# First layer's scores: high and low part of the scaled row in PSUM, in two halves

### What does this kernel compute?

```python
h = jnp.maximum(_layernorm(x, axis=-1), 0.0)
for hd in range(4):
    hw = h * W[hd]                  # (3125, 128)
    s_src = hw @ a[hd, :128]        # the scores of a node, two sides
    s_dst = hw @ a[hd, 128:]
    logits = s_src[src] + s_dst[dst]
    e = jnp.exp(jax.nn.leaky_relu(logits, 0.2))
```

### Which lines change?

`hh_h` in SBUF goes. A tile `part` of four PSUM banks takes half a row (1600 of 3200) of the high part, and then, in place, of the low part. `errors(k)` works through the row in two halves, each with both sides: mask, two multiply-adds per side, subtraction, two multiply-adds per side. `hh` itself is no longer overwritten. `error_made` is counted up in the second half alone.

```diff
--- before.py
+++ after.py
@@ -448,7 +448,9 @@
     with ExitStack() as stack:
         c = Ctx(nc, stack, "once")
         ah, al = c.sb("ah", [P, heads, 2]), c.sb("al", [P, heads, 2])
-        turned_h, hh, hh_h = (c.sb(n, [P, NP])[:, :] for n in ("turned_h", "hh", "hh_h"))
+        turned_h, hh = (c.sb(n, [P, NP])[:, :] for n in ("turned_h", "hh"))
+        HALF = NP // 2
+        part = c.ps("part", (P, 4 * 512))[:, 0:HALF]
         p_rows, e_rows = c.sb("p_rows", [P, 2, 2, NP]), c.sb("e_rows", [P, 2, NP])
         p, e = c.sb("p", [P, 2, NB, D]), c.sb("e", [P, 2, NB, D])
         acc, s, t, u = (c.sb(n, [P, 2, NB, LANES])[:, :, :, :] for n in ("acc", "s", "t", "u"))
@@ -544,21 +546,24 @@
             def errors(k):
 
                 dve.wait_ge(scaled, k + 1)
-                step(dve.tensor_scalar(hh_h.bitcast(I32), hh.bitcast(I32), HIGH_BITS, None, ALU.bitwise_and))
-                for side in range(2):
-                    es = e_rows[:, side, :]
-                    high, low = ah[:, k, side:side + 1], al[:, k, side:side + 1]
-                    if k >= 1:
-                        dve.wait_ge(turned, strips_done("e", k - 1, side))
-                    dve.wait_ge(product_made, 2 * k + side + 1)
-                    step(dve.scalar_tensor_tensor(es, hh_h, high, p_rows[:, k % 2, side, :], ALU.mult, ALU.subtract))
-                    step(dve.scalar_tensor_tensor(es, hh_h, low, es, ALU.mult, ALU.add))
-                    if side == 0:
-                        dve.wait_ge(product_made, 2 * k + 2)
-                        step(dve.tensor_tensor(hh, hh, hh_h, ALU.subtract))
-                    step(dve.scalar_tensor_tensor(es, hh, high, es, ALU.mult, ALU.add))
-                    step(dve.scalar_tensor_tensor(es, hh, low, es, ALU.mult, ALU.add))
-                    dve.sem_inc(error_made, 1)
+                for half in range(2):
+                    at = slice(half * HALF, (half + 1) * HALF)
+                    step(dve.tensor_scalar(part.bitcast(I32), hh[:, at].bitcast(I32), HIGH_BITS, None, ALU.bitwise_and))
+                    for side in range(2):
+                        es = e_rows[:, side, at]
+                        if half == 0 and k >= 1:
+                            dve.wait_ge(turned, strips_done("e", k - 1, side))
+                        if half == 0:
+                            dve.wait_ge(product_made, 2 * k + side + 1)
+                        step(dve.scalar_tensor_tensor(es, part, ah[:, k, side:side + 1], p_rows[:, k % 2, side, at], ALU.mult, ALU.subtract))
+                        step(dve.scalar_tensor_tensor(es, part, al[:, k, side:side + 1], es, ALU.mult, ALU.add))
+                    step(dve.tensor_tensor(part, hh[:, at], part, ALU.subtract))
+                    for side in range(2):
+                        es = e_rows[:, side, at]
+                        step(dve.scalar_tensor_tensor(es, part, ah[:, k, side:side + 1], es, ALU.mult, ALU.add))
+                        step(dve.scalar_tensor_tensor(es, part, al[:, k, side:side + 1], es, ALU.mult, ALU.add))
+                        if half == 1:
+                            dve.sem_inc(error_made, 1)
 
             def sums(k):
                 dve.wait_ge(taken, STRIPS * (4 * k + 5))
```

### What does the profiler show before the change?

One profiled execution on the slowest core, in us unless ns is written; L12 is line 12 of the kernel. 1 busy time (PEld: TensorE's weight loads), 2 busy tenths in 40 slices (PEclk: granted clock), 3 DMA queues, 4 the chain that ended last, 5 costly groups with the idle time before them and its releaser, 6 DMA issues. The chain is left out here.

```text
span 4722.7 us, 47275 instructions
## 1 busy us (share of the span) xinstructions
PE 1606.8 (34%) x10711; PEld 925.9 (20%) x10711; DVE 2838.8 (60%) x4778; ACT 1636.9 (35%) x4317; POOL 2025.3 (43%) x1847
## 2 busy tenths in 40 slices
PE   3170211100000000001765342132222169899989
PEld 2150211000000000000221110021111159444444
DVE  5856499831577778997554333547877867422131
ACT  1340211100456567500766343214444455111010
POOL 0056666555777760003555555247777641000000
PEclk6585555555555555555567666665555579999999
DMA  3000000002766660000222222148888635778846
GB/s 129 14 20 1 3 1 1 1 1 87 199 185 182 185 163 0 0 0 25 45 62 71 63 64 62 39 149 257 257 261 261 202 108 162 276 242 273 276 161 203
DMA packets 215387, 553.44 MB, mean 117 GB/s; under 512 B 46177, under 2 KB 112411, under 8 KB 214404
## 3 DMA queue, kind: packets, MB, share of 16 engines
q0 software_dynamic: 99984, 272.83, 21.0%
q1 hardware_dynamic: 115188, 278.18, 17.3%
HBM read 485.70 MB, written 65.20 MB: 117 GB/s over the span
## 5 line engine op out<-in xcount | busy, mean ns | idle before, releaser
L912 POOL DMA_INDIRECT table<-edges_record,edges_place x391 | 487.2, 1246 | 291.5 <-DMA table<-edges_record,edges_place 183.5
L2707 PE MATMUL fourth_bank<-fourth_tile,fourth_z 128*128 128x512 f16 (+1 forms) x2800 | 560.0, 361 | 19.7 <-DVEq L2868 10.1
L1187 POOL DMA_INDIRECT blend_got<-rec,blend_slot x416 | 400.9, 964 | 370.4 <-DMA blend_got<-rec,blend_slot 256.8
L2069 POOL DMA_INDIRECT heads_got<-rec,heads_slot x416 | 476.9, 1146 | 134.5 <-issue 126.5
L1623 POOL DMA_INDIRECT sum_got<-rec,sum_slot x416 | 457.7, 1100 | 143.4 <-issue 122.6
L247 PE MATMUL blend_count<-blend_mov,blend_stat 128*128 x980 | 340.7, 443 | 359.1 <-DVE blend_mov L1239 261.2
L1697 DVE TENSOR_TENSOR rounds_y<-rounds_y,sum_got 128x516 f32 x416 | 290.9, 699 | 115.1 <-DVE rounds_y L1697 31.0
L203 PE MATMUL edges_p_key<-kept_ident,edges_key_row 128*128 128x128 f32 x4 | 1.1, 428 | 1022.4 <-DVEq L170 1022.4
L2707 PEld LDWEIGHTS fourth_bank<-fourth_tile,fourth_z 128*128 128x128 f16 x2800 | 261.7, 99 | 311.8 <-issue 15.3
L1239 DVE TENSOR_SCALAR blend_mov<-built_iota_low,built_low 128x800 f16 x490 | 218.8, 448 | 172.2 <-PE blend_count L247 99.9
L2158 DVE TENSOR_TENSOR heads_got<-heads_got,heads_factor 128x390 f32<-128x390 f32 x416 | 232.0, 558 | 110.0 <-issue 100.5
(11 more groups left out here) (666 smaller groups left out, 4383.1 us busy)
## 6 DMA issues: line engine op xcount, KB each, us to landing
fourth_tile<-cs SPq DMA_DIRECT2D x100, 800.0 KB, 4.4
fourth_tile<-ct SPq DMA_DIRECT2D x100, 800.0 KB, 4.3
ct<-blend_cst SPq DMA_DIRECT2D x20, 1000.0 KB, 4.3
heads_counts<-ct SPq DMA_DIRECT2D x25, 800.0 KB, 7.8
cs<-heads_flipped SPq DMA_DIRECT2D x25, 800.0 KB, 5.5
attend_cnt<-ct SPq DMA_DIRECT2D x50, 256.0 KB, 2.9
sort_low_wide<-low SPq DMA_DIRECT2D x4, 3136.0 KB
attend_cnt<-ct SPq DMA_DIRECT2D x25, 288.0 KB, 4.0
```

The costliest lines, as they stand in the source:

```text
L912: pool.indirect_dma_start(table, bass.IndirectOffsetOnAxis(ap=K["place"][0:lanes, t:t + 1], axis=0), K["record"][0:lanes, t, :], None).the ...
L1187: pool.indirect_dma_start(got[:, buf, r, :], None, rec_dram, bass.IndirectOffsetOnAxis(ap=slot[:, t:t + 1], axis=0)).then_inc(gathered[t % ...
L2069: pool.indirect_dma_start(got[:, buf, r, :], None, rec_dram, bass.IndirectOffsetOnAxis(ap=slot[:, t:t + 1], axis=0)).then_inc(gathered[buf ...
L2707: last = pe.matmul(bank[m][:, 0:w], z2[s % 2][:, k, part, :], tile[:, n % RING, at:at + w], start=(k == 0 and part == 0), stop=(k == NB - ...
```

### How fast was the old version?

| what | value |
|---|---|
| time, median of 3 runs | 4722.79 us (4718.27 to 4734.42) |
| profiled execution: time / span | 4724.44 us / 4722.7 us |
| busy over the span | PE 1606.8 us (34%), DVE 2838.8 (60%), ACT 1636.9 (35%), POOL 2025.3 (43%) |
| the block of `scores_once` in the span | about 518 to 1089 us |
| L912 over the whole kernel | 391 indirect DMAs, 487.2 us busy, mean 1246 ns |

### Faster or slower?

New time over old: 0.9851, so faster.

| what | before | after |
|---|---|---|
| time, median | 4723.33 us (4714.59 to 4734.42, 8 runs) | 4652.19 us (4647.74 to 4661.7, 7 runs) |
| ratio | | 0.9851, 95% interval 0.9838 to 0.9864 |
| profiled execution: time / span | 4724.44 / 4722.7 us | 4643.59 / 4641.9 us |
| DVE busy, whole kernel | 2838.8 us | 2852.3 us |
| POOL busy, whole kernel | 2025.3 us | 1940.6 us |

What follows compares the result with a forecast made beforehand. GpSimd's scatters were taken to bound the block of the scores, before and after, with VectorE's growth inside its slack. At most 75 us gone, about 5 kept by the AND: 4723 - 70 = 4653; predicted 4655 us, range 4640 to 4695.

Steps and rivals of the forecast that it cites:

- VectorE doesn't end the stage, it has 103 us of slack: Block of the scores: GpSimd's 289 scatters end last, VectorE waits 103.39 us, so its own time matters only beyond that.
- GpSimd needs 289 x 1.69 + 8 = 496 us instead of 571, 75 us less, of which the mask keeps 5: Scatters of the block: freed beside errors, at most 75 us gone; the AND, still reading SBUF, keeps about 5 us.
- VectorE grows by 8 to 15 us in operations and 5 us in waits: VectorE in the block: ten more operations per head and a slower AND, 8 to 15 us; later side 0, 5 us.
- A held scatter ends just as the operation beside it ends: Errors: a scatter takes 3.3 us instead of 0.97, ending as a 3.55 us VectorE operation over two SBUF operands ends.
- The other side, that any long operation holds GpSimd: Errors: any long VectorE operation holds GpSimd, so more, longer ones block it some 12 us more: 4735 us; slower 0.05.

### Why was the prediction right?

The main cause: in the block of the scores GpSimd's 289 scatters end last, and an errors operation of VectorE that reads both tensors from SBUF holds a scatter until it is over. With one operand in PSUM the scatters go at their free pace: 86 of them in 141 us of errors instead of 42, the last starts 74.3 us earlier, and the kernel went from 4723.33 to 4652.19 us, against 4655 predicted. That it is the operand's place, and neither the halves nor the new order, is shown by two kernels. With the tile put back into SBUF and nothing else undone, scatters took 1.62 us beside operations of 1.89 us and 45 us of the 74 were lost again. With the whole row in PSUM and operations of 3.55 us as before, the scatters took 0.97 us and the last one started at 1007.7 us, as after the change. Every run kept the new order of the sides, so what that order does by itself isn't shown; together with the halves, but without PSUM, it brought 29 us.

Point by point:

- *VectorE doesn't end the stage, it has 103 us of slack.* Right. The slack paid for VectorE's longer work and for GpSimd's gain: 103.4 - 74.3 - 19.7 = 9.4 us, the wait that is left in the trace.
- *GpSimd needs 289 x 1.69 + 8 = 496 us instead of 571, 75 us less, of which the mask keeps 5.* The 75 were right (74.3 measured at the block's end, 71.1 in the medians). The 5 were mis-sized: the mask held nothing once it wrote to PSUM. Before, at twice the pace (1.83 us for 3200 elements, both ends in SBUF), it did hold. A scatter that started 0.61 us into one mask ended 0.83 us after it, before the next operation began at 568.03 us:

```profile
564.93 1.93 DVE L547 TENSOR_SCALAR once_hh_h<-once_hh 128x3200 int32<-128x3200 int32 x1 [3.09 <-ACT once_hh L504]
565.54 2.15 POOL L912 DMA_INDIRECT table<-edges_record,edges_place  x1 [0.30 <-issue]
```

After, the mask reads one operand as before but takes 1.83 us for 1600 elements, and the six scatters that started beside it took 0.97 us. Whether the output in PSUM or the lost pace frees the scatter isn't separated by any run.
- *VectorE grows by 8 to 15 us in operations and 5 us in waits.* The sum of about 20 was right, the split was not quite. The first operation of VectorE in the block moved by 0.36 us and the last by 19.7, so 19.3 us were added. Per head the operations grew by 4.1 us, 16.4 in all: 1.8 for the mask, which lost its double pace, the rest for the fixed part of ten more operations. The later side 0 and the other waits cost about 3 us net (among them waits of 5.24 instead of 3.09 us for the scaled row and one of 1.72 us for turned strips).
- *A held scatter ends just as the operation beside it ends.* Loosely read. It ends 0.8 us after the next operation has begun (679.79 + 3.29 = 683.08 against 682.27 in the kernel before):

```profile
679.79 3.29 POOL L912 DMA_INDIRECT table<-edges_record,edges_place  x1 [0.30 <-issue]
682.27 3.55 DVE L555 SCALAR_TENSOR_TENSOR once_e_rows<-once_hh_h,once_al,once_e_rows 128x3200 f32<-128x3200 f32 x1
```

The reading that fits is that it is held at one early point, passes in the gap, and finishes beside the next operation. That is why shorter operations help too: with the tile in SBUF the block closed 29 us earlier than before when the row was worked in halves, and 52 us when it was worked in quarters.
- *The other side, that any long operation holds GpSimd.* Refuted by the row of 3200 in PSUM.

The Trainium skill, GPSIMD Engine Reference, Specifications, says that GpSimd shares its SBUF interfaces with VectorE, with contention for operations in a 2-port mode or with two SBUF inputs. The runs agree: beside the multiply-adds with two SBUF operands a scatter took 3.28 us, beside the mask at double pace up to 2.50 us, and 0.97 us beside both with PSUM in them. That the mask's double pace is the 2-port mode is a reading. What inside the scatter needs the port isn't shown by any run here.

### What carries over to other kernels?

Where GpSimd issues indirect DMAs beside VectorE, look at the duration of one DMA_INDIRECT by stretch: 0.97 us free against 3.3 us beside operations with two SBUF operands was worth 74 us, and the cost appeared only as VectorE's wait for the block, long after the operations that caused it. Free banks of PSUM for one operand remove it, at the price of a mask at half pace and, where the row has to be split to fit, some 0.2 us for every further operation; where no bank is free, shorter operations give gaps and bring part of it (29 us with halves, 52 us with quarters). Check first which engine closes the block: the change lives off VectorE's slack, and only 9 us of it are left.

### What did the runs show of the hardware?

- A scatter seems to need only one passage. Held, it takes the rest of the operation's time and then 0.8 us, whatever the length: 3.28 us beside operations of 3.55 us, 1.62 us beside 1.89 us. One that started up to 0.08 us into an errors operation with two SBUF operands, or in its last 0.15 us, took 0.97 us. So beside operations of 1.9 us or more about one scatter goes out for each.
- The short operations of the sums, 0.58 us with both operands in SBUF, hold a scatter in the same way. In the kernel before, one that started 0.10 us into such an operation took 1.32 us, one at 0.27 us 1.15 us:

```profile
910.24 0.58 DVE L320 TENSOR_TENSOR once_s<-once_p,once_acc 128x400 f32<-128x400 f32 x1
910.34 1.32 POOL L912 DMA_INDIRECT table<-edges_record,edges_place  x1 [0.30 <-issue]
```

But only 6 of the 173 scatters beside them took 1 us or more, some 1 us lost in all; the others started where a hold costs next to nothing, in an operation's first 0.03 us or from 0.43 us on.
- VectorE is hardly slowed by the scatters, and only with both operands in SBUF or at double pace. Sums operations took 0.60 to 0.64 us instead of 0.57 where a scatter started with them (44 of 480 in the kernel before, as at 945.73 us beside the scatter at 945.74), with the tile in SBUF the operations on a quarter row, 1.05 us, took up to 1.11 where one started 0.08 us later, and the mask of half a row, 0.99 us, up to 1.20 where one was under way at its start. With the tile in PSUM the multiply-adds took 1883 to 1885 ns, also those with which a scatter started.
- Nothing was gained or lost in pace by PSUM as such: 3551 ns for 3200 elements with one operand in PSUM, 3552 ns with both in SBUF. The mask is the exception: 995 ns for 1600 elements into SBUF, 1828 ns into PSUM. The Trainium skill, VectorE: DVE Perf Modes, section "Why PSUM operands drop a tier", has fp32 at single pace with any PSUM operand; the mask runs on 32-bit integers, of the same width, and these two numbers agree.
